# Loading attention stacks in halves of 512 tokens, maxima four jobs ahead, and stores and token loads moved to a batch's last group

### What is the reference?

```python
# layer 0: 16 heads of 16, rotary q and k, mask by pages of 64 tokens
scores = jnp.einsum('bqhd,bkhd->bhqk', q, k) * scale
scores = jnp.where(allowed[None, None], scores, jnp.finfo(scores.dtype).min)
out = jnp.einsum('bhqk,bkhd->bqhd', jax.nn.softmax(scores, axis=-1), v).reshape(B, T, E) @ wo
# layer 1: 16 heads of 16, causal, with a bias from six line coordinates of each token and head
std_logits = jnp.einsum('bhid,bhjd->bhij', q, k) * dh ** (-0.5)
plucker_bias = jnp.einsum('bhic,bhjc->bhij', lines_h, Jlines)
logits = std_logits + plucker_bias * plucker_scale[None, :, None, None]
logits = jnp.where(causal[None, None], -jnp.inf, logits)
out = jnp.einsum('bhij,bhjd->bhid', jax.nn.softmax(logits, axis=-1), v)
x = _layernorm(x + attention(x), axis=-1)   # in both layers
```

### Which lines change?

The loads of a stack are cut along the tokens into two halves of 512, each with semaphores of its own. Tokens 0 to 511 of the queries are loaded once step 4 of the 12 of the group that used the buffer is done, those of the keys after step 8, and the second halves of both after step 12. TensorE waits for the first halves ahead of a group's first maxima job and for the second halves ahead of job (4, 0, 0), the seventh. The shift row of the next group is now issued between the first and the second halves. The store of the previous batch's result moves from the end of group 2 to the start of group 3, the token load from the start to the end of group 3. `LEAD` goes from 5 to 4.

```diff
--- before.py
+++ after.py
@@ -479,7 +479,7 @@
                     pe.wait_ge(s_full, b * NNAT + NNAT)
 
 
-LEAD = 5
+LEAD = 4
 
 
 def step_offset(i):
@@ -605,7 +605,7 @@
         s_w = S.sem("weights_loaded"); s_mask = S.sem("masks_loaded"); s_cast = S.sem("masks_cast"); s_page = [S.sem(f"page_rows_loaded{k}") for k in range(NBUF)]
         s_pad = [S.sem(f"constant_rows_set{k}") for k in range(NBUF)]
         s_xr = [S.sem(f"tokens_loaded{k}") for k in range(2)]; s_bo = S.sem("bias_added")
-        s_stk = [S.sem(f"stack_loaded{k}") for k in range(NBUF)]; s_vl = [S.sem(f"values_loaded{k}") for k in range(NBUF)]
+        s_stk = [[S.sem(f"stack_half{h}_loaded{k}") for k in range(NBUF)] for h in range(2)]; s_vl = [S.sem(f"values_loaded{k}") for k in range(NBUF)]
         s_sh = S.sem("shift_high_ready"); s_shl = S.sem("shift_loaded")
         s_ring = S.sem("slot_filled"); s_rd = S.sem("slot_emptied"); s_cb = S.sem("maxima_ready"); s_rec = S.sem("reciprocals_ready")
         s_st = S.sem("scores_ready"); s_ex = S.sem("probs_ready"); s_sel = S.sem("probs_masked"); s_pv = S.sem("values_added"); s_ov = S.sem("output_copied")
@@ -635,22 +635,21 @@
 
         @block.sync
         def _(sp):
-            def load_stacks(G):
+            def load_side(G, side, half):
                 b, g = G // NG, G % NG
                 k = G % NBUF
-                q_src = qk_d[b, 0, g].rearrange("m (p j) t -> (m p) j t", j=HG).bitcast(F32)
-                k_src = qk_d[b, 1, g].rearrange("m (p j) t -> (m p) j t", j=HG).bitcast(F32)
-                sp.dma_start(qst[k][0:32, :, :].bitcast(F32), q_src).then_inc(s_stk[k], 16)
-                sp.dma_start(kst[k][16:48, :, :].bitcast(F32), k_src).then_inc(s_stk[k], 16)
-                sp.dma_start(qst[k][32:48, :, :].bitcast(F32), q_src[0:16]).then_inc(s_stk[k], 16)
-                sp.dma_start(kst[k][0:16, :, :].bitcast(F32), k_src[0:16]).then_inc(s_stk[k], 16)
+                dst = (qst, kst)[side][k]
+                cols = slice(BLK * half, BLK * half + BLK)
+                src = qk_d[b, side, g].rearrange("m (p j) t -> (m p) j t", j=HG).bitcast(F32)
+                both, one = ((0, 32) if side == 0 else (16, 0))
+                sp.dma_start(dst[both:both + 32, :, cols].bitcast(F32), src[:, :, cols]).then_inc(s_stk[half][k], 16)
+                sp.dma_start(dst[one:one + 16, :, cols].bitcast(F32), src[0:16, :, cols]).then_inc(s_stk[half][k], 16)
                 if layer == 1:
                     if G < NBUF:
                         sp.wait_ge(s_pad[k], 2)
-                    for r, (mq, mk) in enumerate(PARTS):
-                        for dst, m in ((qst[k], mq), (kst[k], 2 + mk)):
-                            src = ln_d[b, m, 24 * g:24 * g + 24, :].rearrange("(j p) t -> p j t", j=HG)
-                            sp.dma_start(dst[48 + NL * r:48 + NL * r + NL, :, :].bitcast(F32), src).then_inc(s_stk[k], 16)
+                    for r, parts in enumerate(PARTS):
+                        src = ln_d[b, 2 * side + parts[side], 24 * g:24 * g + 24, cols].rearrange("(j p) t -> p j t", j=HG)
+                        sp.dma_start(dst[48 + NL * r:48 + NL * r + NL, :, cols].bitcast(F32), src).then_inc(s_stk[half][k], 16)
 
             def set_page_rows(k):
                 for dst, r in ((kst[k], 0), (qst[k], 16)):
@@ -668,7 +667,8 @@
             else:
                 sp.dma_start(maskf[:, :], W["maskT1"]).then_inc(s_mask, 16)
             for k in range(NBUF):
-                load_stacks(k)
+                for side, half in ((0, 0), (1, 0), (0, 1), (1, 1)):
+                    load_side(k, side, half)
                 if layer == 0:
                     if k == 0:
                         sp.wait_ge(s_cast, 1)
@@ -681,18 +681,25 @@
 
             for G in range(NGALL):
                 b, g = G // NG, G % NG
+                more = G + NBUF < NGALL
+                if g == 3 and b:
+                    store(b - 1)
+                if more:
+                    sp.wait_ge(s_st, HG * (12 * G + 4))
+                    load_side(G + NBUF, 0, 0)
+                    sp.wait_ge(s_st, HG * (12 * G + 8))
+                    load_side(G + NBUF, 1, 0)
+                if G + 1 < NGALL:
+                    load_shift(G + 1)
+                if more:
+                    sp.wait_ge(s_st, HG * (12 * G + 12))
+                    load_side(G + NBUF, 0, 1)
+                    load_side(G + NBUF, 1, 1)
+                    sp.wait_ge(s_pv, 12 * (G + 1))
+                    load_values(sp, G + NBUF)
                 if g == 3 and 1 <= b < NBATCH - 1:
                     sp.wait_ge(s_out, 16 * b)
                     load_tokens(sp, b + 1)
-                if G + 1 < NGALL:
-                    load_shift(G + 1)
-                if g == 2 and b:
-                    store(b - 1)
-                if G + NBUF < NGALL:
-                    sp.wait_ge(s_st, 12 * HG * (G + 1))
-                    load_stacks(G + NBUF)
-                    sp.wait_ge(s_pv, 12 * (G + 1))
-                    load_values(sp, G + NBUF)
             store(NBATCH - 1)
             sp.wait_ge(s_out, 16 * NBATCH)
 
@@ -743,7 +750,8 @@
                 act.wait_ge(s_z, b + 1)
                 nc.scalar.activation(sd[:, b % 2, :], sd[:, b % 2, :], ACT.Sqrt).then_inc(s_sd, 1)
 
-            act.wait_ge(s_stk[0], 16 * NLD)
+            act.wait_ge(s_stk[0][0], 16 * NLD)
+            act.wait_ge(s_stk[1][0], 16 * NLD)
             for G in range(NBUF):
                 load_values(act, G)
             act.dma_start(wo[:, :, :], W[f"L{layer}_wo"].rearrange("(c p) n -> p c n", p=P)).then_inc(s_w, 16)
@@ -867,7 +875,9 @@
                             pe.wait_ge(s_pad[G], 2)
                             if layer == 0:
                                 pe.wait_ge(s_page[G], 32)
-                        pe.wait_ge(s_stk[G % NBUF], 16 * NLD * (G // NBUF + 1))
+                        pe.wait_ge(s_stk[0][G % NBUF], 16 * NLD * (G // NBUF + 1))
+                    if (qt, c, jjs[0]) == (4, 0, 0):
+                        pe.wait_ge(s_stk[1][G % NBUF], 16 * NLD * (G // NBUF + 1))
                     w = piece_width(qt, c)
                     for a, jj in enumerate(jjs):
                         for par in range(2):
```

### Where does the old version spend its time?

How to read it: one execution, slowest core, us unless ns; L and a number is a source line. 1 busy time by engine, 2 the same in 40 slices (tenths; PEclk the granted TensorE clock), 3 DMA queues, 4 the chain that set the end, 5 groups by cost and what they waited for, 6 DMA issues and landing times. The chain is left out here.

```text
span 2570.5 us, 30920 instructions
## 1 busy us (share of the span) xinstructions
PE 2010.2 (78%) x11090; PEld 1357.4 (53%) x11090; DVE 1323.0 (51%) x2086; ACT 1010.7 (39%) x2122; POOL 490.1 (19%) x441
## 2 busy tenths in 40 slices
PE   7948999999993877758738679779989851999990
PEld 3424555555542766645524345445545451888880
DVE  3547767677643666634556456556656331222225
ACT  2313656666672333323304445546546510111111
POOL 2330001010011333322211101311202216100004
PEclk9977999999997988878958889889989955999995
DMA  6775443435402011146793424355463054565544
GB/s 179 217 183 92 67 67 60 90 52 100 67 18 79 25 41 41 41 132 214 246 141 65 61 43 69 59 76 82 82 79 48 18 181 143 178 196 193 192 146 135
DMA packets 130187, 269.85 MB, mean 105 GB/s; under 512 B 14240, under 2 KB 92992, under 8 KB 127008
## 3 DMA queue, kind: packets, MB, share of 16 engines
q1 hardware_dynamic: 116736, 235.52, 39.3%
q0 software_dynamic: 7632, 24.91, 3.1%
q10 hardware_dynamic: 5712, 8.00, 1.6%
HBM read 176.10 MB, written 89.67 MB: 103 GB/s over the span
## 5 line engine op out<-in xcount | busy, mean ns | idle before, releaser
L761 ACT ACTIVATE at_probs<-at_bank 128x512 f32<-128x512 f32 (+3 forms) x1536 | 694.5, 493 | 581.3 <-PE at_bank L915 561.7
L806 DVE TENSOR_REDUCE at_mx<-at_bank 128x2 f32<-128x1024 f32 (+3 forms) x640 | 696.5, 1116 | 371.8 <-PE at_bank L882 197.7
L875 PE MATMUL at_bank<-at_kst,at_qst 126*128 126x512 f32 (+3 forms) x1536 | 431.4, 381 | 198.0 <-DMA at_kst<-line_parts 125.6
L915 PE MATMUL at_bank<-at_qst,at_kst 128*128 128x512 f32 (+3 forms) x1536 | 537.2, 398 | 31.0 <-DMA at_qst<-at_sh 16.9
L915 PEld LDWEIGHTS at_bank<-at_qst,at_kst 128*128 128x128 f32 x1536 | 275.0, 192 | 316.1 <-ACT at_probs L761 250.3
L875 PEld LDWEIGHTS at_bank<-at_kst,at_qst 126*128 126x128 f32 x1536 | 273.7, 208 | 264.1 <-issue 172.5
L930 PE MATMUL at_bank<-at_probs,at_vaug 128*32 128x512 f32 (+3 forms) x3072 | 335.1, 509 | 0.6
L729 POOL TENSOR_SCALAR_AFFINE_SELECT at_probs<-at_probs 128x512 f32<-128x512 f32 x128 | 81.2, 635 | 614.3 <-ACT at_probs L761 614.3
L715 POOL TENSOR_SCALAR at_xr<-at_xr,at_mv,at_rstd 128x256 f32<-128x256 f32 x64 | 77.1, 1217 | 604.2 <-DVE at_rstd L794 604.2
L1360 ACT ACTIVATE moe_hid<-moe_bank,moe_small 128x256 f32<-128x256 f32 x92 | 38.5, 470 | 337.1 <-PE moe_bank L1553 337.1
L1553 PE MATMUL moe_bank<-moe_xsT,moe_w 128*128 128x256 f32 x736 | 164.4, 382 | 1.2 <-DVE moe_xsT L1462 1.2
(11 more groups left out here) (181 smaller groups left out, 1929.6 us busy)
## 6 DMA issues: line engine op xcount, KB each, us to landing
qk_parts<-pj_nat SPq DMA_DIRECT2D x64, 512.0 KB, 5.5
moe_w<-e_w1T SPq DMA_DIRECT2D x23, 1024.0 KB, 5.5
moe_w<-e_w2T SPq DMA_DIRECT2D x23, 1024.0 KB, 5.5
v_parts<-pj_values SPq DMA_DIRECT2D x8, 2048.0 KB, 9.7
at_qst<-qk_parts SPq DMA_DIRECT2D x32, 512.0 KB
at_kst<-qk_parts SPq DMA_DIRECT2D x32, 512.0 KB
at_vaug<-v_parts SPq DMA_DIRECT2D x26, 512.0 KB, 17.6
pj_xin<-x POOLq DMA_DIRECT2D x10, 1024.0 KB, 10.1
```

The lines of the kernel that those rows point to most:

```text
L761: nc.scalar.activation(probs[:, s % 3, j, off:], bank[:, e % 3, off:], ACT.Exp, scale=SCALE).then_inc(s_ex, 1)
L806: nc.vector.tensor_reduce(out=into, in_=src[:, :, 0:nj * w].rearrange("p b (n w) -> p b n w", n=nj), axis=AX.X, op=ALU.max).then_inc(s_rd, 1)
L875: ins = nc.tensor.matmul(dst[:, par, a * w:a * w + w], qst[G % NBUF][0:RMAX, j, qt * P:(qt + 1) * P], kst[G % NBUF][0:RMAX, j, c * BLK:c * ...
L915: nc.tensor.matmul(bank[:, e % 3, off:], kst[G % NBUF][:, j, kt * P:(kt + 1) * P], qst[G % NBUF][:, j, qb * BLK + off:(qb + 1) * BLK], sta ...
```

### What were the times without the change?

| what | value |
|---|---|
| median of 3 runs | 2571.29 us (2570.12 to 2571.62) |
| profiled execution | 2572.07 us, span 2570.5 us |
| TensorE (PE) busy | 2010.2 us, 78% |
| VectorE (DVE) busy | 1323.0 us, 51% |
| ScalarE (ACT) busy | 1010.7 us, 39% |
| GpSimd (POOL) busy | 490.1 us, 19% |
| maxima on VectorE (L806) | 696.5 us in 640 instructions |
| matmuls of the maxima (L875) | 431.4 us busy, 198.0 us idle before them |
| matmuls of the score steps (L915) | 537.2 us busy, 31.0 us idle before them |
| DMA | 269.85 MB in 130187 packets |

### What was expected?

The prediction took TensorE, in program order, to bound the kernel where the change acts. Waits of 85 + 10 us and 22 us of clock, in all 117, less 35, saved about 82 us: 2489 us, range 2462 to 2528.

### Faster or slower?

| kernel | median, us | runs |
|---|---|---|
| before | 2571.45 | 2570.12 to 2575.42 |
| after | 2441.26 | 2432.03 to 2448.24 |

The profiled execution of after has a span of 2446.6 us, 123.9 us less than the one of before.

A forecast was written before the change was run, and what follows sets the result against it.

The forecast's parts named there:

- 85 us on them: Layer 1's attention: eleven waits of a group's first maximum for the group's stack, 85.3 us, would go.
- 10 us on layer 0's stack waits: Layer 0's attention: TensorE's waits on its stacks, 9.6 us, would go.
- 22 us on the clock: TensorE's slow running after eleven gaps of unlike length: 2 us each on average, 22 us gained.
- the earlier issue of the first halves: Stack loads: first halves issued after a third and two thirds of the group gain over 10 us, mean gap 8.
- the cut of the wait: Second halves, issued as before, are needed six jobs later, about a third of a 42 us group, with half the bytes.
- the 35 us taken back: Estimate subtracted from the 117 us: residual waits, ScalarE and VectorE waits the gaps hid, and queued shift rows.
- Hidden waits: TensorE's waits for ScalarE and VectorE that the gaps hid: part of the 35 us, no size of their own.
- Late shift rows: Shift rows queue behind the keys' first half; most should still arrive in time; part of the 35 us.
- Residual stack waits: Residual waits left after the change: part of the 35 us taken back, no size of their own.
- The openings: Openings of the attention: left as they are, since the shift row there lands behind all three stacks.
- The strongest rival: Stack loads in 2 KB pieces, twice the transfers; shift rows late at 26 group starts, 5 us each: 2590 us; slower 0.05.
- Moving stores and token loads: Stores and token loads: they move without being waited for; no gain was put on them.

### Why was the prediction wrong?

**Main cause of the outcome.** TensorE stood still in layer 1's attention at ten of its sixteen groups, 82.1 us in all, because a group's first maxima job waited for the whole stack. In the group looked at this was 25.1 us after the stack's first load was issued (1448.51 to 1473.61). The change takes these waits away twice over. A kernel with every stack load cut into halves at the group's end, and one wait for all of them, had 64.3 us of such waits and took 2555.06 us. With its wait cut in two as well, and `LEAD` still 5, the waits fell to 2.5 us and the time to 2451.63 us: the first half of the bytes landed 12.7 us after the first issue (1452.95 to 1465.65). With the first halves loaded early, `LEAD` 4 and a single wait for both halves the kernel took 2439.96 us and had no such wait. The changed kernel has both and took 2441.26 us. With everything but the early issue it took 2446.36 us, a difference inside the intervals. That cutting the wait is enough for most of the gain is shown by a run. That early issue is what makes the single wait harmless rests on an estimate for the share of `LEAD`.

**What was right: the place and the gross size.** The prediction named these waits, put 85 us on them (with a second wait in layer 1's opening, the filling of the first buffers), 10 us on layer 0's stack waits and 22 us on the clock, in all 117 us. Measured in the traces these terms are 82.1, 9.6 and 24.8 us, 116.5 in all; the opening's second wait did not go, it was 3.26 us before and is 5.26 us after. Layer 1's score steps took 674.4 us before and 568.4 after. Of these 106.0 us, 82.1 are the stack waits and 21.4 are TensorE's busy time, 574.13 us before and 552.71 after, for the same matmuls (3627 and 3631 in the records), while the mean granted clock of the stretch rose from 0.92 to 0.99. The first four maxima matmuls of a group took 1.09 us after a gap, first line, and 0.56 us without one, second line:

```profile
1428.36 1.09 PE L875 MATMUL at_bank<-at_kst,at_qst 126*128 126x128 f32 x4 [7.98 <-DMA at_kst<-line_parts]
```

```profile
1426.40 0.56 PE L885 MATMUL at_bank<-at_kst,at_qst 126*128 126x128 f32 x4
```

Layer 0 adds 3.4 us of busy time (524.36 to 520.96), so the clock's term was 24.8 us where 22 were forecast. In the trace of before the granted clock was 0.50, that is 1.2 GHz, for the 6 us behind a gap of 11.70 us. The Trainium skill, TensorE: Matmul & The Clock Gate, Part 1, has the array at 1.2 GHz after it idled and at 2.4 GHz when kept busy. The trace agrees.

The mechanism was right in part. The prediction credited the gain to the earlier issue of the first halves and used the cut of the wait only to explain why the second halves aren't late. The 2446.36 us of the kernel that issues all halves at the group's end show that the cut does the same work without any earlier issue.

**The step that failed: the 35 us taken back.** The prediction let residual waits, waits for ScalarE and VectorE that the gaps had hidden, and late shift rows eat 35 of the 117 us. Measured, they come to next to nothing:

- Hidden waits. TensorE's idle time in layer 1's stretch that isn't a stack wait was 674.40 - 574.13 - 82.1 = 18.2 us before and is 568.40 - 552.71 = 15.7 us after. In layer 0 it went from 555.40 - 524.36 - 9.6 = 21.4 to 540.00 - 520.96 = 19.0 us. It fell in both, 4.9 us together, and most of that is `LEAD` 4: with that number alone changed and 68.8 us of stack waits still there, it was 15.7 us in layer 1 and 19.6 us in layer 0. With the gaps removed by the cut of the wait and `LEAD` left at 5 it was 19.0 and 22.2 us, so the gaps had hidden about 0.8 us in each layer. VectorE and ScalarE are busy some 375 and 369 of 568.4 us; a TensorE that doesn't stop leaves them that much room. This could be read from the trace of before, in layer 0, where TensorE ran almost without stack waits and had only 21.4 us of other idle time.
- Late shift rows. They do queue behind other loads now, but the median time to landing rose only from 2.1 to 2.6 us, and they are issued about 9 us ahead of the group's end (1546.24 against 1555.05, both lines below from the kernel after). So none is late by more than 0.4 us in layer 1's stretch: of 21.6 us of such waits there, 21.2 us are the opening's.
- Residual stack waits: none between the first and the last score step, in either layer.

```profile
1546.24 1.18 SPq L662 DMA_DIRECT2D at_qst<-at_sh  x2
...
1555.05 0.60 SPq L645 DMA_DIRECT2D at_qst<-qk_parts  x1
```

With nothing taken back, the prediction's own terms give 2571 - 117 = 2454 us, outside the low end of 2462 that it stated. Some 13 us more were gained than that. In the profiled executions 4.9 us are the other idle time just told and 9.5 us lie ahead of the two stretches of score steps: 2.0 in layer 0's start, 2.9 in layer 1's opening and 4.6 in unchanged code between the attentions; what brought them is open. The last stage gives 7.0 back. Another 7.0 us is the distance from the profiled execution of after, 2448.24 us, to its median.

**The openings** were forecast unchanged, since the shift row there lands behind all three stacks. That nearly held: layer 1's opening, from the start of its first wait to its first score step, took 87.9 us before (1279.59 to 1367.46) and 85.0 us after (1257.58 to 1342.59). The lines of before:

```profile
1319.86 1.09 PE L875 MATMUL at_bank<-at_kst,at_qst 126*128 126x128 f32 x4 [40.27 <-DMA at_kst<-line_parts]
...
1367.46 0.77 PE L915 MATMUL at_bank<-at_qst,at_kst 128*128 128x512 f32 x1 [9.88 <-DMA at_qst<-at_sh]
```

Counted from that start, the first maxima begin 15 us sooner after the change (a wait of 25.53 us in place of 40.27), and most of the gain is waited away at the shift row, 9.88 us before and 21.22 us after. After the change the shift row is issued right behind the last load of the third stack and lands 15 us later:

```profile
1322.14 5.45 SPq L652 DMA_DIRECT2D at_kst<-line_parts  x3
1327.63 1.24 SPq L662 DMA_DIRECT2D at_qst<-at_sh  x2
```

With early issue and a single wait the first maxima waited 37.56 us, the shift row only 10.41 us, and the opening took 83.3 us: starting the maxima sooner does not shorten it.

**The strongest rival** was that rows which lay together for four heads fall into 2 KB pieces, transfer more slowly and make the shift rows late: 2590 us. Its own terms, 26 late group starts of 5 us each with the gaps left in place, would have added up to 2701 us. With the loads cut and nothing else changed the stack landed in 23.5 instead of 25.1 us and the kernel was 0.8% faster, not slower. The packets of the whole program grew from 130187 to 156622 in the changed kernel, at the same 270 MB. That `LEAD` 4 gives a part was not put into the sum: alone it brought 1.2%, with the stack waits down from 82.1 to 68.8 us. It isn't added to the rest, since it shortens mostly the same gaps. Moving stores and token loads was forecast to be worth nothing, and alone it was (ratio 0.9996, 0.9975 to 1.0017).

### What carries over to other kernels?

When an in-order engine waits for one large load, look first at how much of it the next job reads: a semaphore for each part that is needed at a different time took 103 us off here (2555.06 to 2451.63 us), without one byte less and without issuing a load sooner. When every gap in front of the bottleneck engine goes, take back from the forecast only what a trace shows: here a comparable stage almost without gaps (layer 0's attention) had 21.4 us of other idle time, little more than the 18.2 us of the stage with gaps. Two changes that shorten the same wait don't add up; once the slack exceeds the gap, the second is a reserve.

### What did the runs show of the hardware?

The stack's transfer has a fast start and a slow tail. The DMA view of the kernel before from 1448 to 1474 us, which is one stack from its first issue to the end of the wait for it, in 40 slices of 0.65 us (busy share of the 16 engines in tenths, GB/s):

```profile
DMA  0099498990090990069899998353343424333331
GB/s 0 0 353 302 101 277 126 176 227 0 0 403 0 202 202 0 0 63 145 139 132 107 101 120 88 50 101 44 38 57 38 50 44 69 44 44 38 101 126 50
```

In the last 10 us or so the mean busy share is mostly 0.3 to 0.4, at 38 to 126 GB/s. Of the stack's loads those of the line rows are issued and waited for last: each fills six partitions (rows of the stack). A load of values, issued at 1452.81 us, is in the view as well. The Trainium skill, DMA: Bandwidth & Descriptors, Rules for kernel authors, says that an outermost dimension of fewer than 16 confines a DMA to at most that many engines. A busy share of 0.3 to 0.4, that is 5 to 6 of 16, agrees. That the shape of these loads is the reason for the slow tail was not tested.

The last stage, whose code no run changed, took 528.6 us in the trace of before, 535.6 in that of after and 523.6 in that of early issue with one wait. In its first part TensorE is busy longer for the same 839 matmuls, at a lower granted clock; first after, then early issue with one wait:

```profile
1911.00:2176.00 265.00, 171.90 (x839) 153.64 (x836) 70.72 (x219) 28.30 (x59) 63.19 (x54) 0.76 0.49 162
```

```profile
1911.50:2166.00 254.50, 161.68 (x839) 143.62 (x836) 70.74 (x219) 27.90 (x59) 63.17 (x54) 0.79 0.51 169
```

10.2 of the 10.5 us are TensorE's busy time. A difference of 10 us between two variants of this kernel is therefore read from the stretch that was changed, not from the whole time.
